# Second feed-forward product and last layer turned feature-major in a four-stage TensorE pipeline

## The chip, the cores and the metric

The kernel runs on one core of a Trainium2 chip. The core has TensorE (PE, matrix products into PSUM, with a weight load, PEld, ahead of each), VectorE (DVE), ScalarE (ACT), GpSimd (POOL) and SyncE (SP, which here only issues DMAs). Each engine runs its own instruction stream in order; they meet by semaphores. The metric is the device time of one execution, in microseconds (us), as the median of several runs. The profile comes from one further execution; its times stand beside it.

## The reference

The input x has 16 sequences of 256 tokens with 128 features, all float32. Four sublayers follow one another, each as x = layernorm(x + sublayer(x)):

1. a recurrent attention with 16 heads of 8 features, a scan over the tokens,
2. a feed-forward network, whose weights are low-rank products,
3. a gated delta rule with 2 heads of 64 features, behind a causal convolution of 4 taps,
4. a product in the Fourier domain, which is linear, plus a bias.

The two that the change touches are

```python
P = jnp.einsum('bsd,dr->bsr', x, U1)
H = jax.nn.gelu(jnp.einsum('bsr,rf->bsf', P, V1) + b1)      # 512 hidden features
Q = jnp.einsum('bsf,fr->bsr', H, U2)
y = jnp.einsum('bsr,rd->bsd', Q, V2) + b2                   # sublayer 2
y = jnp.real(jnp.fft.ifft(jnp.einsum('bnd,do->bno', jnp.fft.fft(x, axis=-1), w), axis=-1)) + bias   # sublayer 4
```

## The kernel before, in words

The kernel first runs the scan of sublayer 1 over all sequences, up to about 470 us. The change leaves that alone, but for one constant and one small load at the very start. Then it works on pairs of sequences: 512 tokens at a time, held feature-major (128 features by 512 tokens) or token-major (four tiles, TILES = 4, of 128 tokens by 128 features). Layernorm needs token-major tiles, because it takes statistics along the free dimension; the products that follow need feature-major input. A transpose is a call of TensorE with the identity, from SBUF to PSUM.

There are 8 pairs and four stages, run as a pipeline: in iteration i (`run`, L393) pair i is in stage *dense*, pair i - 1 in *entry*, i - 2 in *inverse*, i - 3 in *rest*. So there are 11 iterations, 0 to 10, of which 0, 1, 2 and 7 to 10 are unrolled and 3 to 6 run in a loop of two. The stages:

- *dense*: the end of sublayer 1 with its layernorm, the feed-forward, its layernorm, the input product of sublayer 3 (in_mm) and the convolution (conv0 on ScalarE, three taps on VectorE, L937, then the sigmoid L1170 and xp, L948).
- *entry*: products with W_alpha and W_beta (ab_mm), with W_q and W_k (qk_mm), norms, decays, the scans over tokens (L839), the Gram matrices (gram(0), gram(1)) and the weights made of them (L846, weights(0), weights(1)).
- *inverse*: the inverse of the triangular matrices of the delta rule. Its 16 by 16 diagonal blocks go out to DRAM and come back by DMA rearranged (SP, behind weights(1)), VectorE inverts them (base_inverse, L830 and L833, in three parts), they go out and back again, and TensorE doubles the inverse in levels 4, 5 and 6 (a_times_t, t_times_m). VectorE scales the last level's result into TT (L952, semaphore ttf).
- *rest*: the delta rule's outputs: u_chunk(0), r_mm with its copy on VectorE (L855), nr_mm, u_chunk(1), o1_mm; layernorm of sublayer 3; the last layer (sublayer 4) and its layernorm; the store.

The order on every engine is written out by hand in its `body`: the code order is the instruction order. On TensorE the end of an iteration is in_mm, gram(1), t_times_m(6), the last layer, and the next one begins with turn (transposes of x1), u_chunk(0), ab_mm, hidden(0) and hidden(1), qk_mm, r_mm.

Hidden layer and second product: hidden(k) multiplies 128 of the 512 hidden features for all 512 tokens in one 512-column call; ScalarE adds b1 and takes gelu (`hid`). The second product (L1516 to L1521) is token-major: for each tile a it transposes x1b (x1 with b2 added, a second copy that ScalarE makes at L1118) into PSUM and adds four 128-column calls with `hid` as the weights, so residual and bias come from TensorE. VectorE then takes layernorm statistics from that bank (L881, `stats`), and normalises later (L899).

The last layer (L1605 to L1610) is also token-major: the Fourier product is folded into one matrix `wt` ahead of the loop (with the residual's identity, L777). For each tile it runs one call with `ones_row` (1 by 128) as weights and `row`, the bias, as input, and one call with a tile of x3T as weights and `wt`. One call of a float32 product is two instructions in the trace, a transpose is one.

Of the kernel before, what the change touches and what calls it, by code (L numbers as in the profile page):

```python
# [16 lines left out]
ALU = mybir.AluOpType  # L17
# [4 lines left out]
P = 128  # L22
# [86 lines left out]
def layers_kernel(nc, xT, mats, consts, Wf1, Wf2, Wg, Wo1, Wo2, U1t, V1, U2t, V2, cols, rows, out):  # L109
    ctx = ExitStack()  # L110
    with ctx:
# [22 lines left out]
        col = sb("col", [P, 13])  # L134
        row = sb("row", [1, P])
        LNW, CONVB, BA, BB, CONVW, B1, B2 = 0, 1, 2, 3, 4, 8, 12
# [5 lines left out]
        ones_row = sb("ones_row", [1, P])  # L142
# [85 lines left out]
        x1b = carve(PN)  # L228
# [109 lines left out]
        def two(name):  # L338
# [31 lines left out]
            "r_mm rst_ready o1_mm cell_ready tok3 x3_ready tok4").split()}  # L370
# [6 lines left out]
        def load_all(eng):  # L377
            for dst, src in ((C[:], consts), (W[:], mats), (wf1[:], Wf1), (wf2[:], Wf2), (wg[:], Wg),
                             (wo1[:], Wo1), (wo2[:], Wo2), (u1t[:], U1t), (v1[:], V1), (u2t[:], U2t),
                             (v2[:], V2), (col[:], cols), (row[:], rows), (xtb[:], xT)):  # L380
                eng.dma_start(dst, src).then_inc(load_w, 16)
        LOADED = 14 * 16
# [254 lines left out]
        def _(v):  # L637

            v.memset(ones_row[:], 1.0).then_inc(prep, 1)
# [169 lines left out]
            def body(pair, alt, live):  # L809
# [69 lines left out]
                if dense:  # L879
                    v.wait_ge(G["tok2"], n + 1)  # L880
                    stats(n, 1, 0, bank[0])  # L881
                if entry:

                    v.wait_ge(G["a64_mm"], e + 1)
                    for b in range(PAIR):
# [9 lines left out]
                                    bcol[:].unsqueeze(3).to_broadcast([P, TILES, H1, D1]), ALU.mult).then_inc(G["bk_ready"], 1)  # L895
                    scans(0, bank[2])
# [68 lines left out]
        def _(a):  # L965
            a.wait_ge(load_w, LOADED)
            a.wait_ge(prep, 4)
# [126 lines left out]
            def body(pair, alt, live):  # L1094
# [20 lines left out]
                if dense:  # L1115
                    a.wait_ge(ln_tr[0], 2 * n + 1)
                    a.activation(x1T, bank[1][:], ACT.Copy).then_inc(G["x1_ready"], 1)
                    a.activation(x1b, bank[1][:], ACT.Identity, bias=col[:, B2:B2 + 1]).then_inc(G["x1_ready"], 1)  # L1118
# [46 lines left out]
                if dense:  # L1165
                    a.wait_ge(G["in_mm"], n + 1)
                    a.activation(conv.rearrange("p a n -> p (a n)"), bank[1][:], ACT.Identity, bias=col[:, CONVB:CONVB + 1],
                                 scale=col[:, CONVW + TAPS - 1:CONVW + TAPS]).then_inc(G["conv0"], 1)
                    a.wait_ge(G["conv1"], (TAPS - 1) * (n + 1))
# [4 lines left out]
        def _(pe):  # L1174
# [8 lines left out]
            pe.wait_ge(prep, 5)  # L1183
# [222 lines left out]
            def body(pair, alt, live):  # L1406
# [76 lines left out]
                if dense:  # L1483
                    pe.wait_ge(G["x1_ready"], 2 * n + 2)
                    hidden(0)
                    hidden(1)
# [45 lines left out]

# [118 lines left out]
```

## Time and profile before

| what | value |
|---|---|
| median of 3 runs | 1002.68 us (1002.31 to 1005.19) |
| the profiled execution: its time | 995.7 us |
| the profiled execution: span from first to last instruction | 993.9 us |
| TensorE busy | 798.8 us, 80% of the span |
| VectorE busy | 619.7 us, 62% |
| GpSimd busy | 377.9 us, 38% |
| ScalarE busy | 320.8 us, 32% |
| mean granted clock of TensorE | 0.887 of full speed |

Busy time is the union of an engine's instructions; a matmul's end is modelled, so a busy TensorE is not one at its peak. The timelines that follow give, for each merged piece of work, the start and the length in us from the start of the span, the engine, the line of the kernel (L1176 is the helper through which most products go, so their operands tell them apart), what is written from what, and in brackets how long the engine was idle before it and whose result ended that.

### The profile page before, as it was taken

How to read it: one execution, taken by the hardware profiler on the slowest of the kernel's cores; microseconds unless marked ns; L12 is line 12 of the kernel's file. 1: busy time of each engine (PE TensorE's matmuls, PEld its weight loads, DVE VectorE, ACT ScalarE, POOL GpSimd, SP SyncE). 2: the span in 40 equal slices, each digit the busy share in tenths (PEclk: the TensorE clock that was granted, in tenths of full speed). 3: DMA queues.
4: the chain of work that ended last, by engine and by line, in shares of the span. 5: the costliest groups of instructions: out<-in, count | busy, mean ns of one | idle time of the engine just before them, and what ended most of it. 6: DMA issues, size and time to landing. Idle time of an engine off the chain costs nothing.

```text
span 993.9 us, 11680 instructions
## 1 busy us (share of the span) xinstructions
PE 798.8 (80%) x4030; PEld 566.2 (57%) x4030; DVE 619.7 (62%) x1549; ACT 320.8 (32%) x462; POOL 377.9 (38%) x422
## 2 busy tenths in 40 slices
PE   2678888888787988998457888899898989868585
PEld 1434344444356867675245576768585767647463
DVE  0378787777876666663436675757676776656342
ACT  1752434343452340102234333342424323212010
POOL 0376767676768798771002111111111111111000
PEclk9599999999997999997579898989798979879585
DMA  5000000000000000000000000000000000000000
GB/s 193 0 1 0 1 0 1 0 1 0 1 2 0 1 1 1 0 1 1 0 1 1 11 1 11 2 20 4 17 6 16 6 16 6 4 18 4 19 11 11
DMA packets 25224, 9.65 MB, mean 10 GB/s; under 512 B 19521, under 2 KB 24722, under 8 KB 24914
## 3 DMA queue, kind: packets, MB, share of 16 engines
q1 hardware_dynamic: 25170, 8.99, 3.7%
q8 instruction: 27, 0.44, 0.2%
q14 instruction: 27, 0.22, 0.1%
HBM read 5.83 MB, written 3.15 MB: 9 GB/s over the span
## 4 chain that ended last, share of the span: by engine, by line
PE 38%; issue 23%; DVE 19%; POOL 13%; ACT 3%; DMA 2%; SPq 1%; POOLq 0%; DVEq 0%; ACTq 0%
PE bank L1176 24%; PE bank L1302 5%; PE bank L1309 3%; POOL Z L564 3%; DVE S L735 2%; POOL Z L561 2%; DVE Z L727 2%; PE bank L1298 2%; DVE work L794 2%; POOL rn L613 1%; POOL rstdF L606 1%; DVE work L937 1%; PE bank L1305 1%; DMA xtb<-in_xT_dram 1%; DVE work L833 1%
## 5 line engine op out<-in xcount | busy, mean ns | idle before, releaser
L1176 PE MATMUL bank<-work 128*128 128x128 f32 (+4 forms) x1280 | 158.0, 299 | 48.9 <-DVE work L855 14.9
L1176 PEld LDWEIGHTS bank<-work 128*128 128x128 f32 (+2 forms) x1280 | 133.9, 187 | 84.9 <-issue 21.1
L1176 PE MATMUL bank<-work,C 128*128 128x128 f32 (+5 forms) x448 | 157.4, 462 | 18.8 <-DVE work L678 5.7
L1176 PEld LDWEIGHTS bank<-work,C 128*128 128x128 f32 (+1 forms) x448 | 85.0, 207 | 63.8 <-issue 25.0
L561 POOL TENSOR_TENSOR Z<-S,work 128x576 f32<-128x576 f32 x80 | 102.8, 1285 | 48.4 <-DVE S L735 48.2
L1302 PE MATMUL bank<-Z,C 128*128 128x512 f32 x160 | 91.0, 653 | 37.4 <-POOL Z L561 37.4
L735 DVE TENSOR_REDUCE S<-Z 128x64 f32<-128x320 f32 (+1 forms) x176 | 106.9, 608 | 12.6
L606 POOL TENSOR_TENSOR rstdB<-vepsB,halfpow 128x4 f32<-128x4 f32 x16 | 16.1, 1008 | 231.3 <-DVE vepsB L789 231.3
L564 POOL TENSOR_TENSOR Z<-S,work 128x320 f32<-128x320 f32 x96 | 75.4, 785 | 28.9 <-DVE S L735 28.1
L727 DVE TENSOR_TENSOR Z<-bank,work 128x512 f32<-128x512 f32 x80 | 54.9, 687 | 40.5 <-PE bank L1302 40.2
L1309 PE MATMUL bank<-Z,C 128*128 128x256 f32 x192 | 64.7, 419 | 17.2 <-POOL Z L564 15.2
L606 POOL TENSOR_TENSOR rstdF<-vepsF,halfpow 128x4 f32<-128x4 f32 x16 | 16.9, 1054 | 137.6 <-DVE vepsF L789 137.6
L731 DVE TENSOR_TENSOR Z<-bank,work 128x256 f32<-128x256 f32 x96 | 40.6, 423 | 45.1 <-PE bank L1309 43.2
L613 POOL TENSOR_TENSOR rn<-n2m,halfpow 128x16 f32<-128x16 f32 x8 | 23.2, 2900 | 100.0 <-DVE n2m L863 100.0
L1302 PEld LDWEIGHTS bank<-Z,C 128*128 128x128 f32 x160 | 28.3, 196 | 54.0 <-POOL Z L561 51.6
L1298 PE MATMUL bank<-work,C 128*128 128x256 f32 x160 | 52.3, 410 | 0.0
L1176 PE MATMUL bank<-W,work 128*128 128x128 f32 (+1 forms) x256 | 50.8, 322 | 1.4 <-ACT work L1124 1.4
L1176 PEld LDWEIGHTS bank<-W,work 128*128 128x128 f32 x256 | 43.2, 210 | 6.8 <-ACT work L1124 5.3
L1309 PEld LDWEIGHTS bank<-Z,C 128*128 128x128 f32 x192 | 30.4, 199 | 24.6 <-POOL Z L564 24.4
L1305 PEld LDWEIGHTS bank<-work,C 128*128 128x128 f32 x192 | 40.2, 212 | 6.3 <-issue 1.3
L1298 PEld LDWEIGHTS bank<-work,C 128*128 128x128 f32 x160 | 29.7, 198 | 23.8 <-issue 18.5
L1016 ACT ACTIVATE work<-work,C 128x512 f32<-128x512 f32 x40 | 39.3, 1156 | 9.2 <-PE bank L1176 9.2
(179 smaller groups left out, 1444.8 us busy)
## 6 DMA issues: line engine op xcount, KB each, us to landing
xtb<-in_xT_dram SPq DMA_DIRECT2D x1, 2048.0 KB
out_dram<-work SPq DMA_DIRECT2D x8, 256.0 KB, 2.3
C<-in_consts_dram SPq DMA_DIRECT2D x1, 1600.0 KB
blocks<-work SPq DMA_DIRECT2D x64, 8.0 KB, 1.5
work<-blocks SPq DMA_DIRECT2D x64, 8.0 KB, 1.7
W<-in_mats_dram SPq DMA_DIRECT2D x1, 832.0 KB
work<-blocks SPq DMA_DIRECT2D x8, 64.0 KB, 2.2
blocks<-work SPq DMA_DIRECT2D x8, 64.0 KB, 2.0
```

The costliest lines, as they stand in the source:

```text
L561: pool.tensor_tensor(Z4[h][:], S[h][:].unsqueeze(3).to_broadcast([P, BH, D0, RANK + 1]), A4[p][:, ns, :].unsqueeze(2).to_broadcast([P, BH, ...
L564: pool.tensor_tensor(Z[h][:], S[h][:].unsqueeze(3).to_broadcast([P, BH, D0, 5]), A[p][:, k, bs, :].unsqueeze(2).to_broadcast([P, BH, D0, 5 ...
L606: pool.tensor_tensor(rstd[st][:], veps[st][:], halfpow[:, 0:TILES].unsqueeze(2), ALU.pow).then_inc(ln_pow[st], 1)
L727: v.tensor_tensor(z[:, :, :, 0:RANK], bank[h][:].rearrange("p (b v y) -> p b v y", y=RANK, v=D0), B4[p][:, ns, :].unsqueeze(2).to_broadcas ...
L731: v.tensor_tensor(z[:, :, :, 0:4], bank[h][:, 0:4 * BH * D0].rearrange("p (b v y) -> p b v y", y=4, v=D0), B[p][:, k, BH * h:BH * h + BH, ...
L735: v.tensor_reduce(S[h][:], z[:], AX.X, ALU.add).then_inc(s_ready[h], 1)
L1016: a.activation(vm4[p][:, :, r, :].rearrange("p n t -> p t n"), vcs[s % 2].rearrange("p (t q) b -> p t (q b)", t=4), ACT.Copy, scale=K("row ...
L1176: return pe.matmul(o, w, x, start=start, stop=stop)
L1298: nc.tensor.matmul(bank[h][:].rearrange("p (n e y) -> p n e y", e=2, y=4)[:, :, :, 2:4], K("sum8"), vm4[p][:, ns, :, :].rearrange("p b v ( ...
L1302: nc.tensor.matmul(bank[h][:].rearrange("p (n y) -> p n y", y=RANK), K("sum8"), Z4[h][:, :, :, 0:RANK].rearrange("p b v y -> p (b v) y"), ...
L1305: nc.tensor.matmul(bank[h][:, 0:4 * BH * D0].rearrange("p (n y) -> p n y", y=4)[:, :, 2:4], K("sum8"), vm[p][:, k, bs, :, :].rearrange("p ...
L1309: nc.tensor.matmul(bank[h][:, 0:4 * BH * D0], K("sum8"), Z[h][:, :, :, 0:4].rearrange("p b v y -> p (b v) y"), start=False, stop=True, ski ...
```

## The change

The second product becomes feature-major: four 512-column calls, one for each block of 128 hidden features, with `w2` as weights. VectorE adds b2 (now a column of `col`) and x1T to the result and writes `x2f` to SBUF; TensorE transposes it into the same bank, behind v_mm; the statistics move down VectorE's order, from ahead of the decay scans to behind bkt. The copy x1b goes.

The last layer becomes one 512-column call with `wt` as weights, placed ahead of t_times_m(6); ScalarE adds the bias (a column of `col`) and writes it into `cell`, between conv0 and the sigmoid; TensorE transposes it into the same bank behind t_times_m(6). `row`, `ones_row`, their load and memset go.

```diff
 # VectorE
                 if dense:
-                    v.wait_ge(G["tok2"], n + 1)
-                    stats(n, 1, 0, bank[0])
+                    v.wait_ge(G["w2_mm"], n + 1)
+                    v.scalar_tensor_tensor(x2f, bank[0][:], col[:, B2:B2 + 1], x1T, ALU.add, ALU.add).then_inc(G["x2f_ready"], 1)
                 if entry:
...
+                if dense:
+                    v.wait_ge(G["tok2"], n + 1)
+                    stats(n, 1, 0, bank[0])
+                if entry:
                     scans(0, bank[2])
 # ScalarE
                     a.activation(x1T, bank[1][:], ACT.Copy).then_inc(G["x1_ready"], 1)
-                    a.activation(x1b, bank[1][:], ACT.Identity, bias=col[:, B2:B2 + 1]).then_inc(G["x1_ready"], 1)
...
                                  scale=col[:, CONVW + TAPS - 1:CONVW + TAPS]).then_inc(G["conv0"], 1)
+                if rest:
+                    a.wait_ge(G["out_mm"], r + 1)
+                    a.activation(cell, bank[6][:], ACT.Identity, bias=col[:, B3:B3 + 1]).then_inc(G["outf_ready"], 1)
+                if dense:
                     a.wait_ge(G["conv1"], (TAPS - 1) * (n + 1))
                     a.activation(sg, conv.rearrange("p a n -> p (a n)"), ACT.Sigmoid).then_inc(G["sgx"], 1)
 # TensorE
-                    pe.wait_ge(G["x1_ready"], 2 * n + 2)
+                    pe.wait_ge(G["x1_ready"], n + 1)
...
                     pe.wait_ge(G["hid_act"], FB * (n + 1))
-                    for a in range(TILES):
-                        turned(tile(bank[0], a), tile(x1b, a))
-                        for k in range(FB):
-                            x = mm(tile(bank[0], a), tile(hid[:, k, :], a), w2[:, k, :], False, k == FB - 1)
-                    x.then_inc(G["tok2"], 1)
+                    for k in range(FB):
+                        x = mm(bank[0][:], w2[:, k, :], hid[:, k, :], k == 0, k == FB - 1)
+                    x.then_inc(G["w2_mm"], 1)
...
                     x.then_inc(G["v_mm"], 1)
+                if dense:
+                    pe.wait_ge(G["x2f_ready"], n + 1)
+                    for a in range(TILES):
+                        x = pe.transpose(tile(bank[0], a), tile(x2f, a), K("ident"))
+                    x.then_inc(G["tok2"], 1)
+                if entry:
                     pe.wait_ge(G["dec_ready"], PAIR * (e + 1))
...
+                if rest:
+                    pe.wait_ge(G["x3_ready"], r + 1)
+                    mm(bank[6][:], wt[:], x3T).then_inc(G["out_mm"], 1)
                 if inverse:
                     t_times_m(6)
                 if rest:
-                    pe.wait_ge(G["x3_ready"], r + 1)
+                    pe.wait_ge(G["outf_ready"], r + 1)
                     for a in range(TILES):
-                        mm(tile(bank[6], a), ones_row[:], row[:], True, False)
-                        x = mm(tile(bank[6], a), tile(x3T, a), wt[:], False, True)
+                        x = pe.transpose(tile(bank[6], a), tile(cell, a), K("ident"))
                     x.then_inc(G["tok4"], 1)
```

## Rows read from the trace of the kernel before

**Rows 1.** TensorE's timeline at the end of iteration 4.

```profile
699.74 1.62 PE L1176 MATMUL bank<-work 128*64 128x64 f32 x16 [1.54 <-DVE work L943]
701.29 0.79 PE L1176 MATMUL bank<-row,ones_row 1*128 1x128 f32 x2
...
706.94 1.06 PE L1392 MATMUL bank<-C,work 128*128 128x128 f32 x4
707.79 1.81 PE L1176 MATMUL bank<-work 128*128 128x64 f32 x8
```

**Rows 2.** Busy time by stretch: stretch, length, five engines, PEclk, DMA share, GB/s.

```profile
704.00:707.00 3.00, 3.00 (x11) 2.15 (x10) 0.00 (x0) 0.00 (x0) 0.00 (x0) 0.50 0.13 12
```

**Rows 3.** VectorE's timeline around the ends of iterations 3, 4, 5 and 8.

```profile
645.53 1.29 DVE L846 TENSOR_TENSOR work<-bank,work 128x512 f32<-128x512 f32 x2
...
661.18 0.61 DVE L855 COPY work<-bank 64x128 f32<-64x128 f32 x2 [2.36 <-PE bank L1176]
...
700.06 1.29 DVE L846 TENSOR_TENSOR work<-bank,work 128x512 f32<-128x512 f32 x2
...
701.86 0.74 DVE L952 TENSOR_SCALAR work<-bank 64x256 f32<-64x256 f32 x2
...
713.06 0.17 DVE L830 TENSOR_TENSOR work<-work 64x15 f32<-64x15 f32 x1 [1.87 <-issue]
...
715.72 0.61 DVE L855 COPY work<-bank 64x128 f32<-64x128 f32 x2 [0.46 <-PE bank L1176]
...
754.53 1.29 DVE L846 TENSOR_TENSOR work<-bank,work 128x512 f32<-128x512 f32 x2
...
763.38 0.17 DVE L830 TENSOR_TENSOR work<-work 64x15 f32<-64x15 f32 x1 [0.35 <-DMA work<-blocks]
...
912.66 1.29 DVE L846 TENSOR_TENSOR work<-bank,work 128x512 f32<-128x512 f32 x2 [0.44 <-PE bank L1176]
...
923.85 0.60 DVE L855 COPY work<-bank 64x128 f32<-64x128 f32 x2
```

**Rows 4.** Timeline around the second product of iteration 4; hidden of iteration 5.

```profile
666.24 0.28 PE L1180 MATMUL bank<-C,work 128*128 128x128 f32 x1
...
668.21 1.27 DVE L875 TENSOR_TENSOR work<-bank,rn 128x512 f32<-128x512 f32 x2
...
670.26 0.60 PE L1176 MATMUL bank<-work,C 128*128 128x256 f32 x2
...
716.93 1.88 PE L1176 MATMUL bank<-work,w 128*128 128x512 f32 x4
```

**Rows 5.** TensorE's timeline at boundary 2/3 and behind it.

```profile
595.91 1.10 PE L1176 MATMUL bank<-work 128*128 128x64 f32 x8 [1.19 <-DVE work L952]
...
602.16 0.45 PE L1176 MATMUL bank<-work 128*64 128x64 f32 x8
...
606.88 3.62 PE L1176 MATMUL bank<-work,w 128*128 128x512 f32 x4
```

**Rows 6.** ScalarE's timeline in iteration 5.

```profile
713.68 1.28 ACT L1105 ACT_TABLE_LOAD   x1
714.98 1.26 ACT L1105 ACTIVATE work<-bank,col 128x512 f32<-128x512 f32 x2
```

**Rows 7.** Timeline, all engines: the last layer in iterations 9 and 10.

```profile
959.29 0.89 DVE L783 BATCH_NORM_STATS2 statB<-bank 128x6 f32<-128x128 f32 x4 [2.91 <-PE bank L1176]
...
981.16 0.79 PE L1176 MATMUL bank<-row,ones_row 1*128 1x128 f32 x2 [0.69 <-ACT work L1164]
...
987.06 0.89 DVE L783 BATCH_NORM_STATS2 statB<-bank 128x6 f32<-128x128 f32 x4 [7.75 <-PE bank L1176]
```

**Rows 8.** Groups by line and shape: busy us, mean ns, idle before.

```profile
L937 DVE SCALAR_TENSOR_TENSOR work<-bank,col,work 128x510 f32<-128x510 f32 x8 | 5.9, 741 | 1.6 <-ACT work L1167 1.6
```

**Rows 9.** VectorE's timeline: the scans of iterations 1 and 4.

```profile
534.48 2.62 DVE L839 TENSOR_TENSOR_SCAN work<-bank,C 128x128 f32<-128x128 f32 x8
...
676.82 1.37 DVE L839 TENSOR_TENSOR_SCAN work<-bank,C 128x128 f32<-128x128 f32 x4 [1.48 <-PE bank L1176]
```

More of the change, by code:

```diff
@@ L106, with layers_kernel @@
 W_AT = {n: i for i, n in enumerate(W_NAMES)}
-def layers_kernel(nc, xT, mats, consts, Wf1, Wf2, Wg, Wo1, Wo2, U1t, V1, U2t, V2, cols, rows, out):
+def layers_kernel(nc, xT, mats, consts, Wf1, Wf2, Wg, Wo1, Wo2, U1t, V1, U2t, V2, cols, out):
     ctx = ExitStack()
@@ L133, in layers_kernel @@
         v2 = sb("v2", [32, P])
-        col = sb("col", [P, 13])
-        row = sb("row", [1, P])
-        LNW, CONVB, BA, BB, CONVW, B1, B2 = 0, 1, 2, 3, 4, 8, 12
+        col = sb("col", [P, 14])
+        LNW, CONVB, BA, BB, CONVW, B1, B2, B3 = 0, 1, 2, 3, 4, 8, 12, 13
         wgx = sb("wgx", [P, P])
@@ L141, in layers_kernel @@
         dft = sb("dft", [P, 2, P])
-        ones_row = sb("ones_row", [1, P])
         eps = sb("eps", [P, 1])
@@ L227, in layers_kernel @@
         x1T = carve(PN)
-        x1b = carve(PN)
+        x2f = carve(PN)
         hid = carve(FB, PN)
@@ L369, in layers_kernel @@
             "diag_out diag_in base_step dinv_ready dinv_out tt_in tr_mm ti0_ready m1_mm m1_ready x_mm ti_ready tt_ready ttf v_mm bv_ready nr_mm x2s_ready rhs_ready u_mm u_ready "
-            "r_mm rst_ready o1_mm cell_ready tok3 x3_ready tok4").split()}
+            "r_mm rst_ready o1_mm cell_ready w2_mm x2f_ready out_mm outf_ready tok3 x3_ready tok4").split()}
         ln_stat, ln_eps, ln_pow, ln_out, ln_tr = ([sem(f"{n}{x}") for x in "FB"] for n in (
@@ L379, in load_all @@
                              (wo1[:], Wo1), (wo2[:], Wo2), (u1t[:], U1t), (v1[:], V1), (u2t[:], U2t),
-                             (v2[:], V2), (col[:], cols), (row[:], rows), (xtb[:], xT)):
+                             (v2[:], V2), (col[:], cols), (xtb[:], xT)):
                 eng.dma_start(dst, src).then_inc(load_w, 16)
-        LOADED = 14 * 16
+        LOADED = 13 * 16
         GROUPS = 2
@@ L637, in _ @@
         def _(v):
-            v.memset(ones_row[:], 1.0).then_inc(prep, 1)
             v.memset(eps[:], LN_EPS).then_inc(prep, 1)
@@ L966, in _ @@
             a.wait_ge(load_w, LOADED)
-            a.wait_ge(prep, 4)
+            a.wait_ge(prep, 3)
             c3 = lambda x: x.rearrange("p (t b) -> p t b", b=NB)
@@ L1182, in _ @@
             pe.wait_ge(load_w, LOADED)
-            pe.wait_ge(prep, 5)
+            pe.wait_ge(prep, 4)
             pe.wait_ge(rinit, 1)
@@ L1638 @@
                                 A["L1_attn_b_beta"][:, None], A["L1_attn_conv_w"].reshape(P, TAPS),
-                                A["L0_ffn_b1"].reshape(FB, P).T, A["L0_ffn_b2"][:, None]], 1),
-        "rows": A["L1_ffn_bias"][None],
+                                A["L0_ffn_b1"].reshape(FB, P).T, A["L0_ffn_b2"][:, None], A["L1_ffn_bias"][:, None]], 1),
     }
```

## The prediction, before the change was run

> **What bounds the kernel now.** I read the page first, its busy shares and the 40 slices, and then only the second half of the span, since the diff leaves the first stage alone. From about 488 us on, the four-stage pipeline runs 11 iterations (i = 0 to 10) of some 54 us. I then read the timelines of TensorE and VectorE around the end of an iteration, because the larger edit lies there.
>
> At the end of i = 4 TensorE ends gram(1) at 698.20, idles 1.54, then runs t_times_m(6) from 699.74, the 16 instructions of the last layer from 701.29 to 706.94, turn, and u_chunk(0) of the next iteration at 707.79 [rows 1]. The last layer takes 5.65 us, 0.71 us a call: the granted clock in that stretch is 0.50, that is 1.2 GHz [rows 2]. It fell around 700, after the idle time ahead of t_times_m(6), and it comes back some ten us later.
>
> VectorE's timeline shows what waits for this. weights(1) (L846) ends at 700.06 + 1.29 = 701.35; I call that point W. The base inverse (L830) starts at 713.06 and the copy of r_mm's result (L855) at 715.72, after waiting for TensorE [rows 3]. From L855 to the next W it is 40.1 us almost to the tenth (661.18 to 701.35, 715.72 to 755.82). So an iteration is W to L855 plus 40.1, and L855 stands 14.36, 14.37, 13.12, 14.56, 12.40 and 9.90 us behind W at the six boundaries 3/4 to 8/9 (first, second and last shown). That interval is where the last layer sits, and it is TensorE's chain: L855 waited for it there, 2.36 us in one row.
>
> **The last layer.** Removed: eight calls between t_times_m(6) and turn, 5.65 us at the lower clock. Added: one 512-column call before t_times_m(6), one activation, four transposes after it. The call costs 0.94 (two of that shape take 1.88 [rows 4]) and goes into TensorE's idle time between gram(1)'s end (698.20) and 699.74; x3T, which it waits for, is copied before in_mm runs, so nothing queued behind it, t_times_m(6) first, is held up at 2.4 GHz; at 1.2 GHz it takes 1.81 (two take 3.62 [rows 5]) and t_times_m(6) slips by about 0.3. Four transposes take 0.85 at 1.2 GHz (706.94 to 707.79), half of it at 2.4.
>
> On ScalarE the bias activation stands between conv0 and the sigmoid. Behind its wait are the sigmoid's table load, the sigmoid, and with them xp on VectorE and the TTF scaling (L952). The load is placed directly ahead of the function that needs it, so it no longer runs while ScalarE waits for the convolution. In time: call done 699.2, activation 0.63 (two take 1.26), load 1.28, sigmoid 0.63 [rows 6]: 701.8. xp started right behind W, at 701.35, so it starts 0.5 later, and L952, which ended at 702.60 [rows 3], ends at 703.1 = W + 1.75. u_chunk(0) waits for that, and no longer for the last layer: 703.1 instead of 707.79.
>
> The load's row is 1.28 and the next activation starts 0.02 us behind it [rows 6]. The Trainium skill (ScalarE: Activation LUTs, What ACT_TABLE_LOAD costs) puts a drain of about 1.38 us beside a load of about 1.28. The load agrees with this trace, the drain does not show in it; by the page u_chunk(0) would start at W + 3.1 and the five boundaries would give back up to 3 us between them.
>
> What is late next. From u_chunk(0) to r_mm's end TensorE needs 6.7 at 2.4 GHz (595.91 to 602.61, in the boundary 2/3 that has no last layer [rows 5]): W + 8.5. VectorE cannot follow: the base inverse needs the diagonal blocks, written out and read back by DMA behind W. Where it waited for them it started 7.56 behind W (755.82 to 763.38 [rows 3]), and its first five steps take 2.20 (713.06 to 715.72 less the wait of 0.46): L855 at W + 9.8 at the earliest. Statistics and normalisation of the last layer (about 4 us behind L952) end at W + 6, inside that wait. If the lower clock holds from 700 to 710 as before, the 6.9 us from 703.1 on do 3.45 of that work, the other 3.25 end near 713.3, and L855 follows at W + 12.05. Between 9.8 and 12.05 I take 10.9, the middle: the gap that the clock fell after is half filled, but a new one opens while u_chunk(0) waits for L952. Gain: 68.81 - 5 x 10.9 = 14.3 us (8.6 to 19.8). At 8/9, with its 9.90, nothing.
>
> In i = 9 the same block made VectorE wait 2.91 [rows 7]; between 0 and 2.9 I take 1.5, since L952 and the activation are next. In i = 10 the block is the path itself, 981.16 to 987.06, 5.90 us at 1.2 GHz [rows 7]. After: call 1.81, activation 0.63 with 0.3 for two hand-overs, transposes 1.06: 3.8, a gain of 2.1.
>
> **The second product.** Before: 16 calls and 4 transposes, 666.24 to 670.26, 4.02 us. After: four 512-column calls, 3.76 [rows 4], and four transposes behind v_mm, 0.43. Nothing is saved in columns: a group of four 128-column calls with its transpose takes 4.02 / 4 = 1.0, one 512-column call 0.94. a64_mm starts 0.26 earlier (kqt_ready allows 0.78, since L875 ends at 669.48 [rows 4]), the transposes give 0.43 back. Added on VectorE: one scalar_tensor_tensor from PSUM, 0.74 [rows 8], ahead of the scans; the statistics (0.89 as at 987.06, about 1.4 with their aggregation) move behind bkt. In i = 3 to 7 VectorE idled 1.48 ahead of the second group of scans, since o1_mm lies between the two products that feed them [rows 9]; the 1.4 go there. From -0.4 to +0.2 each, I take -0.2: -1.0. In i = 1 and 2 there is no such gap (eight scans run in one piece, 2.62 [rows 9]), so the statistics delay them: +1.4 and, with a DMA wait of TensorE behind, +0.9. In i = 0 product, addition, transposes and statistics stand in a row: +1.1 (0.74, 0.43, two hand-overs, less 0.26), less the second copy of x1 that goes (0.6): +0.5. Sum: +1.8 (0 to 3.5). The second copy hides behind ab_mm elsewhere; ones_row, its memset and one load go at the start, behind far longer loads: 0.
>
> **Sum.** -14.3 - 1.5 - 2.1 + 1.8 = -16.1 us on the profiled execution of 995.7 (span 993.9): 979.6. The runs shown have a median of 1002.68, 7 us above it; I carry the difference over: **986.6 us**. Less than about 0.3% (3 us) cannot be told from no change.
>
> **Rivals.**
> B. TensorE keeps 2.4 GHz across the boundaries; the DMA alone holds L855, at W + 9.8. For it: boundary 2/3 stayed at full clock. -19.8 - 2.9 - 2.1 + 0 = -24.8: 977.9. Against: it has no last layer in it, and the other five all fell to the lower level.
> C. The clock falls as before, L855 at W + 12.05: -8.6 - 0 - 2.1 + 1.8 = -8.9: 993.8.
> E. No change: the moved statistics cost 1.45 in each of i = 1 to 7 (+10.2) and +0.5 in i = 0, on top of C's -10.7: 1002.7. Against it: the wait of 1.48.
> D. Slower: the clock falls at the boundary and stays low until the second product is done. Then hidden(2) and (3) cost 1.74 more (3.62 against 1.88), of which some 0.8 is not slack, and the second product with its transposes 8.1 instead of 4.0: +4.7 an iteration, five times, against C's gain: -8.9 + 23.5 = +14.6: 1017.3. It decides from 1.8 an iteration, that is when the lower clock covers about 40% of this. For it: i = 3 ran hidden(2) and (3) at 1.2 GHz [rows 5]; against: it had recovered by the second product there.
> P. A 512-column call could be much cheaper by the column than 128-column ones; then the second product ends as early as kqt_ready lets a64_mm start, 0.78 earlier instead of 0.2 in five iterations: 983.7. The rows above (1.0 against 0.94) speak against it. The Trainium skill has such a rule (TensorE: Matmul & The Clock Gate, Back-to-back issue gap: sustained about 81 ns at 128 columns, 131 at 512); no row here shows that ratio.
>
> **Numbers.** A (forecast) 0.48, B 0.16, C 0.18, P 0.02, E 0.07, D 0.09. Faster by over 0.3%: A, B, C, P = 0.84; same 0.07; slower 0.09. The range runs from B's 977.9, a little below for its rounding, to past C's 993.8: 977 to 997.
>
> **What would show it.** Right: TensorE's 512-column call of the last layer stands between gram(1) and t_times_m(6); u_chunk(0) starts near W + 1.8; VectorE's base inverse is released by a DMA near W + 7.6; L855 lies between W + 9.8 and W + 12; L855 to the next W stays at 40. Wrong: t_times_m(6) held up by the new call by more than 0.5; xp more than 1 us behind W; the second scans no longer waiting and ending later in i = 3 to 7; the granted clock at 0.5 in the second product.

## The result

The changed kernel takes 974.29 us, the median of four runs (973.59 to 977.19). The kernel before takes 1002.49, also of four runs (1001.14 to 1005.19). The ratio is 0.9745, with a 95% interval of 0.9706 to 0.9784: 28.2 us less. The prediction had the direction and said 986.6, with 977 as the lower end of its range; the time lies below that.

The profiled execution of the changed kernel took 974.96 us (span 973.2), that of before 995.7 (span 993.9). Between these two traces there are 20.7 us. The other 7.5 come from where the profiled executions stand: that of before was 6.8 us quicker than its median, that of the change 0.7 slower.

The page after: busy time by engine, and the granted TensorE clock in 40 slices of the span.

```profile
PE 769.3 (79%) x3758; PEld 524.6 (54%) x3758; DVE 627.3 (64%) x1556; ACT 321.7 (33%) x462; POOL 378.6 (39%) x422
PEclk9789999999997999999678798999999999979595
```

TensorE is busy 29.5 us less than before (798.8), VectorE 7.6 us more (619.7), and the mean granted clock is 0.910 instead of 0.887.

TensorE's timeline at the end of iteration 4 (start, length, engine, line, operation, tiles and shapes, count; in brackets the idle time ahead and what ended it). It answers to [rows 1] and [rows 4]. Helper lines moved: L1176 is now L1180, L1392 is L1396.

```profile
697.27 1.13 PE L1180 MATMUL bank<-work 64*128 64x256 f32 x8 [1.36 <-DVE work L843]
698.34 1.12 PE L1180 MATMUL bank<-work,wt 128*128 128x512 f32 x2
699.95 1.15 PE L1180 MATMUL bank<-work 128*64 128x64 f32 x16 [0.49 <-DVE work L944]
701.02 0.66 PE L1618 MATMUL bank<-C,work 128*128 128x128 f32 x4
701.52 0.60 PE L1396 MATMUL bank<-C,work 128*128 128x128 f32 x4
703.57 1.10 PE L1180 MATMUL bank<-work 128*128 128x64 f32 x8 [1.45 <-DVE work L953]
...
712.01 0.71 PE L1180 MATMUL bank<-work 128*128 128x128 f32 x4 [1.74 <-DVE work L852]
712.56 3.54 PE L1180 MATMUL bank<-work,w 128*128 128x512 f32 x4
...
716.88 3.70 PE L1180 MATMUL bank<-work,w 128*128 128x512 f32 x8
```

The last layer's call stands right behind gram(1) and fills the idle time of 1.54 that [rows 1] shows ahead of t_times_m(6); what is left there, 0.49, is a wait for VectorE's copy. Eight calls and 5.65 us have become one call and four transposes. The clock did not fall in this stretch, as the windows say (stretch, length, busy us of PE, PEld, DVE, ACT and POOL with counts, granted clock, DMA share, GB/s), which answer to [rows 2]:

```profile
699.00:704.00 5.00, 3.06 (x30) 2.29 (x28) 4.33 (x11) 3.20 (x4) 0.00 (x0) 1.00 0.06 5
704.00:707.00 3.00, 3.00 (x13) 1.71 (x12) 1.79 (x11) 0.90 (x2) 1.01 (x1) 1.00 0.15 14
712.00:717.00 5.00, 4.99 (x17) 2.84 (x18) 4.52 (x17) 1.37 (x2) 2.13 (x1) 0.66 0.00 0
701.56:711.56 10.00, 7.26 (x38) 4.48 (x35) 6.08 (x28) 6.60 (x11) 1.01 (x1) 1.00 0.19 41
```

It falls later, after the 1.74 us for which r_mm's successor waited for VectorE: hidden(2) and (3) take 3.54 instead of 1.88. That costs nothing here: L852 to the next W is 40.20, where it was 40.10. VectorE's timeline of the same boundary, then that of the scans in iteration 5 and in iteration 1, answers to [rows 3] and [rows 9] (L846 is L843, L855 is L852, L952 is L953, L839 is L836):

```profile
700.27 1.29 DVE L843 TENSOR_TENSOR work<-bank,work 128x512 f32<-128x512 f32 x2
702.16 0.69 DVE L949 TENSOR_TENSOR work<-work 128x512 f32<-128x512 f32 x1 [0.61 <-ACT work L1174]
702.77 0.74 DVE L953 TENSOR_SCALAR work<-bank 64x256 f32<-64x256 f32 x2
...
709.23 0.17 DVE L827 TENSOR_TENSOR work<-work 64x15 f32<-64x15 f32 x1 [1.80 <-DMA work<-blocks]
...
711.35 0.60 DVE L852 COPY work<-bank 64x128 f32<-64x128 f32 x2
...
727.00 1.37 DVE L836 TENSOR_TENSOR_SCAN work<-bank,C 128x128 f32<-128x128 f32 x4 [0.16 <-PE bank L1180]
...
536.78 0.88 DVE L780 BATCH_NORM_STATS2 statF<-bank 128x6 f32<-128x128 f32 x4
...
538.20 2.62 DVE L836 TENSOR_TENSOR_SCAN work<-bank,C 128x128 f32<-128x128 f32 x8
```

W is 701.56. The base inverse starts 7.67 behind it and is released by the DMA that reads the diagonal blocks back; L852 starts at W + 9.79 and no longer waits for TensorE. ScalarE and SP of the same stretch, answering to [rows 6]:

```profile
699.50 0.69 ACT L1171 ACTIVATE work<-bank,col 128x512 f32<-128x512 f32 x1 [2.77 <-PE bank L1180]
700.21 1.28 ACT L1174 ACT_TABLE_LOAD   x1
701.50 0.63 ACT L1174 ACTIVATE work<-work 128x512 f32<-128x512 f32 x1
...
701.72 3.84 SPq L491 DMA_DIRECT2D blocks<-work  x8
...
706.67 0.54 SPq L493 DMA_DIRECT2D work<-blocks  x1
```

Over the six boundaries 3/4 to 8/9 the r_mm copy stands 11.10, 9.79, 9.72, 10.09, 9.03 and 9.19 us behind W, where it stood at 14.36, 14.37, 13.12, 14.56, 12.40 and 9.90. The first five sum to 49.73 instead of 68.81.

Where the 20.7 us between the traces are, by the same two VectorE lines: five boundaries -19.1; boundary 8/9 -0.7; i = 9 (from that copy to the next one) -2.65; i = 10 and the end (from there to the last normalisation) -1.9; i = 0 to 2 +4.9; the rest of i = 2 to 8, outside the boundaries 3/4 to 8/9, -2.9; and +1.6 because the first stage, the same code in both, ended later (its last output reaches VectorE's first pipeline statistics at 485.51 instead of 483.88; in the other traces it comes between 482.9 and 486.2, in w2_only's at 490.4).

### The profile page after: what moved, and what is told of

It is laid out like the page before. It is cut to its first block, busy times and chain, and to the rows that moved or that the text cites. A ratio compares the mean times of both kernels' runs of the same rounds, so it can differ in the third digit from the quotient of the medians.

```text
span 973.2 us, 11144 instructions
## 1 busy us (share of the span) xinstructions
PE 769.3 (79%) x3758; PEld 524.6 (54%) x3758; DVE 627.3 (64%) x1556; ACT 321.7 (33%) x462; POOL 378.6 (39%) x422
## 4 chain that ended last, share of the span: by engine, by line
PE 36%; issue 22%; DVE 20%; POOL 13%; ACT 3%; DMA 3%; SPq 2%; POOLq 0%; DVEq 0%; ACTq 0%
PE bank L1180 22%; PE bank L1306 5%; POOL Z L562 3%; PE bank L1313 3%; DVE S L732 2%; POOL Z L559 2%; DVE Z L724 2%; PE bank L1302 2%; DVE work L791 2%; POOL rn L611 1%; POOL rstdF L604 1%; SPq L491 1%; DVE work L843 1%; DMA work<-blocks 1%; DVE work L830 1%
## 5 line engine op out<-in xcount | busy, mean ns | idle before, releaser
L1180 PE MATMUL bank<-work 128*128 128x128 f32 (+4 forms) x1280 | 153.9, 294 | 52.8 <-DVE work L852 18.5
L1180 PEld LDWEIGHTS bank<-work 128*128 128x128 f32 (+2 forms) x1280 | 128.9, 181 | 93.7 <-issue 22.2
L1180 PE MATMUL bank<-work,C 128*128 128x128 f32 (+5 forms) x448 | 156.3, 460 | 19.5 <-DVE work L675 7.0
L1180 PEld LDWEIGHTS bank<-work,C 128*128 128x128 f32 (+1 forms) x448 | 85.2, 204 | 67.7 <-issue 28.1
L604 POOL TENSOR_TENSOR rstdB<-vepsB,halfpow 128x4 f32<-128x4 f32 x16 | 16.1, 1009 | 194.0 <-DVE vepsB L786 194.0
L1180 PE MATMUL bank<-work,w 128*128 128x512 f32 x128 | 66.4, 657 | 3.5 <-ACT work L1106 2.8
L1180 PE MATMUL bank<-W,work 128*128 128x128 f32 (+1 forms) x256 | 52.1, 328 | 1.4 <-ACT work L1124 1.4
L1180 PEld LDWEIGHTS bank<-W,work 128*128 128x128 f32 x256 | 44.3, 215 | 6.8 <-ACT work L1124 5.0
L1180 PEld LDWEIGHTS bank<-work,w 128*128 128x128 f32 x128 | 25.5, 210 | 35.1 <-issue 25.7
L1309 PEld LDWEIGHTS bank<-work,C 128*128 128x128 f32 x192 | 40.3, 212 | 6.1 <-issue 1.3
```

The source lines that it names most:

```text
L604: pool.tensor_tensor(rstd[st][:], veps[st][:], halfpow[:, 0:TILES].unsqueeze(2), ALU.pow).then_inc(ln_pow[st], 1)
L1180: return pe.matmul(o, w, x, start=start, stop=stop)
L1309: nc.tensor.matmul(bank[h][:, 0:4 * BH * D0].rearrange("p (n y) -> p n y", y=4)[:, :, 2:4], K("sum8"), vm[p][:, k, bs, :, :].rearrange("p ...
```

## Experiments

Two theories stood against each other. **First:** what the change removes is time that TensorE spends at the lower clock in the one-row and 128-column calls at the boundary. **Rival:** it removes instructions and columns, at whatever clock, or the gain is in the second product. All diffs are against the kernel before unless another is named; "before" ran beside each group (medians 1000.4 to 1001.6).

**control: the kernel before again, unchanged.**

> The kernel before, unchanged, for the spread of its runs and a second trace. Theory 1 (clock): the profiled execution of before, 995.7 us at a mean granted clock of 0.887, was one with little time at 1.2 GHz; its timed runs lie 1001 to 1005 because the clock falls for longer at the iteration ends, so over the runs the time falls as the mean granted clock rises, some 2 us or more for each 0.01, and a trace of a run above 1000 us shows W to L855 longer than 14.4 us at several boundaries. Theory 2 (offset): a run and a profiled run differ by something outside the pipeline, about 7 us, whatever the clock; then the boundaries are as in the first trace. Ratio 1.00 by both.

Measured: median 1001.52 (12 runs, 995.53 to 1005.08), ratio 1.003 [0.9999, 1.006]; the 23 runs of before beside it reach from 991.58 to 1008.07. Its profiled execution took 1003.27. The windows of W to W + 10 at boundary 4/5, and VectorE's copy there, behind a W of 704.22:

```profile
704.22:714.22 10.00, 10.00 (x30) 7.11 (x31) 4.05 (x17) 1.56 (x3) 1.01 (x1) 0.50 0.10 14
...
718.69 0.61 DVE L855 COPY work<-bank 64x128 f32<-64x128 f32 x2 [1.29 <-PE bank L1176]
```

The five intervals are 15.61, 14.47, 14.50, 14.49 and 14.98, together 74.05 where the first trace had 68.81: 5.2 of the 7.6 us between the two executions of one program. Another 3.4 lie between the W of i = 1 and that of i = 2 (48.4 here, 45.0 in the first trace), and smaller differences go the other way. Cutting the stretch from W - 2 to W + 16 into microseconds, TensorE was at 1.2 GHz for 57.6 of the 90 us of these five boundaries, against 44.4 in the first trace and 14.1 after the change. So the time before the change is not one number with an offset; the interval that the change touches varies by itself. Two traces show this for two executions. For single runs the mean granted clock of the whole span does not tell the order (control's quickest run, 995.53, had 0.882, its slowest, 1005.08, had 0.886), so that this is all of their spread is not shown.

**last_only and w2_only: each half of the change alone** (the hunks of the last layer, L1169 to L1172, L1610 to L1618 and the bias column; and the hunks of the second product, with x2f, the moved statistics and the transposes).

> Only the last layer is changed (one 512-column call ahead of t_times_m(6), bias on ScalarE, four transposes); the second product stays token-major. Theory 1: nearly all of the gain is here. By the trace after, the second product's part cost 4.9 us in iterations 0 to 2 and gave 2.5 back later, so this kernel is about 2 us faster than the whole change: 970 to 974 us, ratio 0.968 to 0.972. Rival: the part of the gain that the forecast missed (12 us) is the second product's; then this kernel stays near 985 us, ratio 0.983.

> Only the second product is changed (four 512-column calls, addition on VectorE, transposes, statistics behind bkt); the last layer stays token-major. Theory 1: +4.9 in iterations 0 to 2, -2.5 in 3 to 7, so 1003 to 1006 us, ratio 1.000 to 1.004. Rival (512-column calls and the copy saved are the missing gain): 990 us, ratio 0.988.

Measured: last_only 975.91 (6 runs, 975.23 to 976.78), 0.976 [0.9714, 0.9807]; w2_only 1000.71 (12 runs, 988.13 to 1006.77), 0.9977 [0.9936, 1.0019]. Nearly all of the gain is the last layer's, though last_only lies above the 970 to 974 expected of it and w2_only below its 1003. The second product's interval holds 1.

**nobias: the four one-row bias calls left out.**

```diff
-    mm(tile(bank[6], a), ones_row[:], row[:], True, False)
-    x = mm(tile(bank[6], a), tile(x3T, a), wt[:], False, True)
+    x = mm(tile(bank[6], a), tile(x3T, a), wt[:])
```

> The kernel before with the last layer's four bias calls left out (the output lacks the last bias): four 128-column calls behind t_times_m(6), no other change. In the trace before, each of the eight calls costs 0.42 us at 2.4 GHz, twice what the same shape costs in the second product (0.22). If that is the alternation of one-row and 128-row weights, the block falls to 0.9 us at 2.4 GHz or 1.8 at 1.2, not to half (1.7 and 2.8). Theory 1 (clock): the fall ahead of the block stays, u_chunk(0) to r_mm stays slow, L855 comes 11 to 13 us behind W: 982 to 992 us. Theory 2 (work removed): L855 comes 9.8 behind W as after the change: 974 to 979 us.

Measured: 971.4 (970.72 to 972.65), 0.9709 [0.9665, 0.9752], below even the lower of the expectations, and a little below the changed kernel. Four calls of about 0.7 us at seven places that matter would be some 20 us; 29 went. TensorE's block at boundary 4/5:

```profile
700.83 1.77 PE L1176 MATMUL bank<-wt,work 128*128 128x128 f32 x8
```

The next call, turn, starts at 702.44: the block takes 1.61 us instead of 5.65 [rows 1], most of it still at 1.2 GHz. So the four calls that stay became quicker, too.

**fullbias: the same eight calls at the same place, the bias calls with 128-row operands instead of one-row ones.**

```diff
-    mm(tile(bank[6], a), ones_row[:], row[:], True, False)
+    mm(tile(bank[6], a), K("mean"), row[:], True, False)   # row: the bias in all 128 rows
```

> The kernel before with the bias call's one-row operands replaced by 128-row ones (weights: the matrix of 1/128, input: the bias in every row); same eight calls, same place, same result. Without the bias calls the kernel took 971 us, and the clock came back right behind the last layer; with them it stays at 1.2 GHz for ten us. Theory 1 (the one-row calls are what costs: each switch between one-row and 128-row weights is paid, and the clock does not come back while they run): eight calls of about 0.22 us at 2.4 GHz, 1.8 us a block, 3.5 at 1.2; L855 near W + 10; 971 to 980 us. Theory 2 (it is the number of calls behind t_times_m(6)): half of the block is gone only where the calls are gone; 990 to 1000 us.

Measured: 980.65 (975.2 to 985.07), 0.9789 [0.9732, 0.9846], just past the 980 at which the first theory's range ended. Only the bias calls' operands differ, and some 70% of nobias's gain is there. TensorE's timeline, and the window from its W of 701.44:

```profile
699.84 1.97 PE L1176 MATMUL bank<-work 128*64 128x64 f32 x16 [1.54 <-DVE work L943]
...
702.32 0.64 PE L1176 MATMUL bank<-wt,work 128*128 128x128 f32 x2
702.75 0.63 PE L1176 MATMUL bank<-row,C 128*128 128x128 f32 x2
...
701.44:711.44 10.00, 10.00 (x46) 7.84 (x45) 4.06 (x18) 4.04 (x7) 1.01 (x1) 0.78 0.17 35
```

At half the clock these calls follow each other every 0.43 us (702.32 to 702.75); the one-row pairs of [rows 1] took 0.71 a call at the same clock. And the clock was back by u_chunk(0), some 6 us after its fall instead of ten.

**gapbias: the bias as one 512-column product of 128-row operands in the idle time ahead of t_times_m(6), then four 128-column calls added to it.** ScalarE, VectorE and the second product are as before.

```diff
+    pe.wait_ge(G["x3_ready"], r + 1)
+    mm(bank[6][:].rearrange("p (a c) -> p a c", c=P), K("mean"),
+       row[:].unsqueeze(1).to_broadcast([P, TILES, P]), True, False)
 ...                                        # t_times_m(6)
-    mm(tile(bank[6], a), ones_row[:], row[:], True, False)
-    x = mm(tile(bank[6], a), tile(x3T, a), wt[:], False, True)
+    x = mm(tile(bank[6], a), tile(x3T, a), wt[:], False, a == TILES - 1)
```

> The kernel before with one bias product for all four tiles (512 columns, 128-row operands) ahead of t_times_m(6), in TensorE's idle time, and the four 128-column calls of the last layer added to it behind t_times_m(6); ScalarE and VectorE as before, second product as before. Theory 1: no one-row call, the idle time filled, no activation and no late table load in ScalarE's queue: the boundary is held by the DMA, L855 9.0 to 10 us behind W, 969 to 974 us, some 2 us below the change. Rival (the four calls of 128 columns on the path cost more than four transposes): 975 to 978 us.

Measured: 976.01 (971.56 to 981.95), 0.9751 [0.9706, 0.9796], above the 969 to 974 that I had expected of it and inside the rival's 975 to 978. It equals the change without a feature-major product, an activation or a transpose. Its four 128-column calls and its 512-column call:

```profile
698.36 1.13 PE L1176 MATMUL bank<-row,C 128*128 128x512 f32 x2
699.97 1.15 PE L1176 MATMUL bank<-work 128*64 128x64 f32 x16 [0.49 <-DVE work L943]
701.05 1.16 PE L1176 MATMUL bank<-wt,work 128*128 128x128 f32 x8
```

So four 128-column calls (1.16) cost what one 512-column call costs (1.13).

**fill: the kernel before, with the last layer's 512-column product computed ahead of t_times_m(6) and not used.** The eight calls stay.

```diff
+    pe.wait_ge(G["x3_ready"], r + 1)
+    mm(bank[6][:], wt[:], x3T)
 ...                                        # t_times_m(6), then the eight calls
```

> The kernel before with one call more: the last layer's 512-column product is also issued ahead of t_times_m(6), as in the change, but its result is not used and the eight calls stay. Theory 1 (the clock falls because TensorE idles ahead of t_times_m(6), and the call that fills that idle time holds it): although TensorE has 0.9 us more to do at each of 8 boundaries, the block runs at 2.4 GHz in most of them, 3.3 us in place of 5.1 to 5.7, and u_chunk(0) to r_mm too: 4 to 15 us faster, ratio 0.985 to 0.996. Theory 2 (the gain is the work removed and its place in the order, the clock only follows): 0 to 2 us slower, ratio 1.000 to 1.002.

Measured: 988.76 (984.51 to 991.59), 0.9891 [0.984, 0.9942]. Work that nobody needs makes the kernel 11 us faster. The window is from its W of 697.74:

```profile
694.52 1.12 PE L1176 MATMUL bank<-work,wt 128*128 128x512 f32 x2
...
697.21 0.48 PE L1176 MATMUL bank<-row,ones_row 1*128 1x128 f32 x2
697.62 0.49 PE L1176 MATMUL bank<-wt,work 128*128 128x128 f32 x2
...
697.74:707.74 10.00, 9.74 (x50) 6.47 (x50) 4.98 (x23) 5.47 (x9) 1.01 (x1) 1.00 0.19 41
```

The clock stays at 2.4 GHz through the boundary; over the five boundaries the lower clock takes 10.2 us instead of 44 to 58. And the one-row calls take 0.41 each at the full clock (697.21 to 697.62), as long as fullbias's calls at half of it.

**late and late2: the changed kernel with the 512-column call put behind t_times_m(6), so that the idle time stays; late2 also moves ScalarE's bias activation behind the sigmoid.**

```diff
-    pe.wait_ge(G["x3_ready"], r + 1)
-    mm(bank[6][:], wt[:], x3T).then_inc(G["out_mm"], 1)
 ...                                        # t_times_m(6)
+    pe.wait_ge(G["x3_ready"], r + 1)
+    mm(bank[6][:], wt[:], x3T).then_inc(G["out_mm"], 1)
```

> The changed kernel with the last layer's 512-column call moved from ahead of t_times_m(6) to behind it; nothing else. TensorE's idle time ahead of t_times_m(6) is empty again, and call, bias and transposes stand in a row behind it. Theory 1 (the call's place holds the clock): the clock falls to 1.2 GHz in most boundaries as in the kernel before, u_chunk(0) to r_mm runs slow, L855 comes 12 to 14 us behind W, and the kernel takes 985 to 995 us. Theory 2 (it is the eight calls that are gone, whatever the place): the chain behind t_times_m(6) is 1.8 us longer, part of it in the wait for the diagonal blocks: 975 to 982 us.

Measured: 999.54 (997.69 to 1002.25), 0.9986 [0.9963, 1.0008]. All of the gain was gone, more than the 985 to 995 that the first theory gave, which asked for a further cause. The rows are of TensorE, ScalarE and VectorE at boundary 4/5, then the window from its W of 703.75:

```profile
704.04 2.08 PE L1180 MATMUL bank<-work,wt 128*128 128x512 f32 x2
706.90 1.12 PE L1617 MATMUL bank<-C,work 128*128 128x128 f32 x4 [0.78 <-ACT work L1171]
...
710.23 1.97 PE L1180 MATMUL bank<-work 128*128 128x64 f32 x8 [1.36 <-DVE work L953]
...
706.16 0.69 ACT L1171 ACTIVATE work<-bank,col 128x512 f32<-128x512 f32 x1 [7.24 <-PE bank L1180]
706.86 1.28 ACT L1174 ACT_TABLE_LOAD   x1
...
708.82 0.69 DVE L949 TENSOR_TENSOR work<-work 128x512 f32<-128x512 f32 x1 [5.07 <-ACT work L1174]
...
703.75:713.75 10.00, 7.87 (x24) 4.79 (x23) 3.72 (x17) 3.58 (x5) 1.01 (x1) 0.50 0.09 13
```

The bias activation waits for the later call, and the sigmoid with its table load, queued behind it on ScalarE, waits with it: xp starts 5.07 late, the TTF scaling behind it, and u_chunk(0) at W + 6.5 instead of W + 2.0. That is the queue which the prediction priced at half a microsecond; there it was covered by the early call. late2 takes this away and leaves the idle time:

> The changed kernel with the 512-column call behind t_times_m(6), as in the run late, and ScalarE's bias activation behind the sigmoid, so that the convolution's chain no longer waits for it. In late the sigmoid waited for that call and VectorE waited 4.9 us for ScalarE at the boundary. Theory 1 (that queue was most of late's loss): u_chunk(0) starts near W + 4 in place of W + 6.3, and the kernel takes 976 to 986 us. Theory 2 (the empty idle time ahead of t_times_m(6) and the clock that falls there were the loss): it stays at 990 to 1000 us.

Measured: 974.67 (972.8 to 978.01), 0.9746 [0.9695, 0.9796]: the change's own time, a little below the 976 to 986 of the first theory.

```profile
696.35 1.15 PE L1179 MATMUL bank<-work 128*64 128x64 f32 x16 [1.54 <-DVE work L944]
697.43 1.12 PE L1179 MATMUL bank<-work,wt 128*128 128x512 f32 x2
...
697.96:707.96 10.00, 8.29 (x42) 4.97 (x40) 5.56 (x26) 6.36 (x10) 1.01 (x1) 1.00 0.19 41
```

The idle time of 1.54 is back, and at this boundary the clock stays up all the same, as it does at 5/6 and 7/8; at 3/4 and 6/7 it fell for 3.4 us each. With this the simple form of the first theory fell: filling the idle time is not by itself what the change lives on. The time at 1.2 GHz from W - 2 to W + 16, summed over the five boundaries of each trace from the granted clock of one-microsecond windows, puts the kernels side by side:

| | idle time of 1.54 stays | a 512-column call in it |
|---|---|---|
| one-row bias calls | before 44.4, control 57.6 | fill 10.2 |
| 128-row bias calls, or none | fullbias 27.5, nobias 27.3, late2 9.1 | after 14.1, last_only 14.9, gapbias 14.7 |

late, with TensorE waiting 0.78 and 1.36 more behind its call, has 57.1. In these traces either of the two alone, idle time or one-row calls, goes with 9 to 28 low microseconds, neither with 14 to 15, both together with 44 to 58. late shows that one-row calls are not needed for it, and boundary 2/3 does, too. It has the idle time of 1.54, but no last layer, and stayed at 2.4 GHz until W + 10 in the first trace [rows 5]; in the traces of nobias, gapbias, last_only and split the clock was low there for 10.2 us, and after the change for 6.8. This is u_chunk(0) there after the change, 1.97 us where [rows 5] has 1.10:

```profile
602.43 1.97 PE L1180 MATMUL bank<-work 128*128 128x64 f32 x8 [0.28 <-DVE work L953]
```

So the table says what went together with a low clock in single executions; it is no rule for when the clock falls.

**split, split_last and gapsplit: the new bound.** The diagonal blocks go out in eight DMAs that SP issues one after the other, 3.84 us. Here ScalarE issues four of them behind the sigmoid: in the changed kernel (split), in last_only (split_last) and in gapbias (gapsplit).

```diff
 # SP
-    for q in range(DIAG):
+    for q in range(0, DIAG, 2):
 # ScalarE, behind the sigmoid
+    a.wait_ge(G["ap_ready"], SOLVES // 2 * (e + 1))
+    for q in range(1, DIAG, 2):
+        a.dma_start(...).then_inc(G["diag_out"], 16)
```

> The changed kernel with four of the eight DMAs that write the diagonal blocks issued by ScalarE behind the sigmoid, the other four by SP; same transfers. In the trace after, the base inverse starts at W + 6.9 to 9.0, released by a DMA, and L855 follows 2.1 later without a wait on TensorE. Theory 1 (the boundary is now held by that round trip, of which the issue on one queue is 3.8 us): the base inverse starts 1.5 to 2 us earlier, L855 stops at TensorE's r_mm near W + 8.7: 0.5 to 1.2 us at each of seven boundaries, 967 to 971 us. Rival (TensorE's chain is as long): no change, 973 to 976 us.

> As the run before it, with the second product as in the original kernel (token-major), that is, last layer changed and DMA issue split. If the second product's part is worth nothing, this kernel takes what the split changed kernel takes, within 2 us; if its losses in iterations 0 to 2 outweigh, it is 2 to 4 us faster than that, if its gains in 3 to 7 do, 2 to 4 us slower.

> As the run before it, with half of the DMAs that write the diagonal blocks issued by ScalarE. Theory 1: the split is worth what it was on the changed kernel (974.3 to 966.5) and on the one with the last layer alone (975.9 to 965.4): 8 to 10 us, so 960 to 965 us, the fastest of all. Rival (ScalarE's activation was no burden and the four calls of 128 columns are now on the path, since the DMA no longer hides them): 965 to 969 us.

Measured: split 966.51 (965.08 to 968.05), 0.9658 [0.9625, 0.9691], just below the 967 to 971 expected; split_last 965.37 (964.22 to 966.03), 0.9647 [0.9615, 0.9679]; gapsplit **959.03** (957.62 to 961.38), 0.958 [0.9543, 0.9617], below the 960 to 965 expected. In gapsplit, at boundary 4/5 (W of 692.60) the two queues, and at 5/6 (W of 741.97) VectorE:

```profile
692.76 1.86 SPq L493 DMA_DIRECT2D blocks<-work  x4
692.77 1.92 ACTq L1176 DMA_DIRECT2D blocks<-work  x4
695.89 0.55 SPq L495 DMA_DIRECT2D work<-blocks  x1
...
747.79 0.17 DVE L830 TENSOR_TENSOR work<-work 64x15 f32<-64x15 f32 x1 [0.67 <-DMA work<-blocks]
...
750.02 0.61 DVE L855 COPY work<-bank 64x128 f32<-64x128 f32 x2
```

The reading back is issued 3.3 us behind W, where the changed kernel has 5.1, the base inverse starts 5.8 behind it at 5/6 instead of 7.6, and the copy stands at W + 8.05. Where the changed kernel's copy waited for the DMA alone, this pays: gapsplit's five intervals sum to 42.06, gapbias's to 48.58; another 3.3 us lie at boundary 2/3, where gapbias's trace had the lower clock and gapsplit's did not, and 2.1 in i = 0 to 2. In split the five sum to 46.90, against 49.73 after the change: with its later u_chunk(0) the copy waits for TensorE again at 5/6, 6/7 and 7/8, and the rest of its 8 us is spread over the other stages, two of them in i = 0 to 2. At two of its boundaries, 3/4 and 4/5, the base inverse still began 7.7 to 7.8 behind W. At 4/5 the loop of two turns, and VectorE was idle for 1.82 us ahead of the base inverse there without waiting for anything that the profile shows; it was so at this boundary for 1.99 in gapsplit, 1.92 in control and 1.87 before [rows 3]. So in the changed kernel two limits fall together at 4/5, and the split did not move that one. At 3/4 the reading back was issued 5.3 us behind the first write, at 4/5 3.1; why is not shown. gapsplit is faster than both kernels of the comparison.

## Why the prediction was wrong

**What held.** The bound was read from the right place: it is the interval from W to the r_mm copy. Its new shape came as the working says: the call directly behind gram(1), t_times_m(6) not held up by it; xp 0.61 behind its old place (0.5 was worked out); u_chunk(0) at W + 2.0 (1.75); the base inverse released by a DMA at all six boundaries, 6.9 to 9.0 behind W (7.6); L852 to the next W between 38.7 and 40.2 (40; the kernel before has 38.3 to 40.2). The wait of 1.48 ahead of the second scans [rows 9] is 0.16 now, so the moved statistics went into it as said, and rival E fell with that.

**The step that failed first: 10.9 for the copy.** The working has 9.8 if TensorE stays at 2.4 GHz and 12.05 if the clock falls, and takes the middle, since "a new one opens while u_chunk(0) waits for L952". That new gap is there (1.45 us in front of u_chunk(0) at 4/5), and the clock did not fall in it: 1.00 from 699 to 707. Of the five boundaries it fell between that gap and the copy at 3/4 alone, from W + 3.7 to W + 7.1, and there, too, the copy waited for the base inverse, which the DMA released at W + 8.97, and not for TensorE. The five intervals average 9.95, close to rival B's 9.8. The term of -14.3 measured -19.1. The rows had evidence for B: boundary 2/3 has such a gap, too (1.19, [rows 5]), and stayed at the full clock. I held against it that it has no last layer, when it was the form of that last layer which the change removes. But this evidence was weaker than it looked, as the clock did fall at 2/3 after the change (under late2). In late2, with the old gap restored and a further one of 0.78 behind it, the clock stayed up at 4/5 as well.

**The step that cost more: carrying 7 us over.** 995.7 less 16.1 is 979.6; to this I added the 7 us by which the runs' median lay above the profiled execution, as if they were a fixed cost that the profile leaves out. They were not. Of the twelve kernels above some profiled runs lay above their median (control 1003.27 against 1001.52) and some below (fill 984.88 against 988.76), and the changed kernel's is 0.7 above. The 995.7 was a quick execution of a kernel that varies, and what varies is in good part the interval that the change replaces: 68.81 in that trace, 74.05 in control's. A term that is the difference between a varying interval and a fixed one should be written by its end, W + 9.8, and the sum then gives the time after; the saving against the median is larger than against a quick execution. Without the carrying-over the same sum ends at 979.6, and rival B's at 970.9; the changed kernel's profiled execution took 974.96. The lower end of the range, 977, is B's sum with the same 7 us in it, and so the time fell below it.

**Smaller terms.** i = 9 gave 2.65 (1.5 was taken, 0 to 2.9 stood as bounds): in the new trace VectorE waits 0.17 for the transposes there, where it had waited 2.91 [rows 7]. i = 10 gave 1.9 (2.1); its call took 2.07 where 1.81 was taken, its transposes 1.11 (1.06). This is the end after, answering to [rows 7]:

```profile
962.33 2.07 PE L1180 MATMUL bank<-work,wt 128*128 128x512 f32 x2 [0.69 <-ACT work L1164]
...
965.18 1.11 PE L1618 MATMUL bank<-C,work 128*128 128x128 f32 x4 [0.78 <-ACT work L1171]
```

Between the two traces the stretches outside the boundaries 3/4 to 8/9, where the second product lies, came to +4.9 in i = 0 to 2 (+2.8 was said) and -2.9 behind them (-1.0): +2.0 in sum, where +1.8 stood. That the sums agree is luck in part. From the W of i = 1 to that of i = 2 the first trace took 45.0 us; those of control, fill, fullbias, nobias, gapbias and last_only, with the same code there, took 47.3 to 48.4. Against these six, the four traces with the new second product and the old DMA issue (after, w2_only, late, late2) are some 3 us longer up to the W of i = 1, and 1 to 3 shorter from there to the W of i = 2. In iteration 1 the rows above show the place: the statistics stand directly ahead of the eight scans, which start at 538.20. w2_only's interval of the ratio holds 1, so a cost of 2 us is neither confirmed nor excluded by times.

**The table load and the wide call.** The load of the sigmoid's table takes 1.28 (700.21), the sigmoid starts 0.01 behind its end, and u_chunk(0) came at W + 2.0. The drain of about 1.38 us that the Trainium skill puts beside a load (ScalarE: Activation LUTs, What ACT_TABLE_LOAD costs) does not show here either; with it W + 3.1 was worked out. Four 128-column calls take 1.16 us and one 512-column call 1.13, both in gapbias at the full clock: rival P fell by these rows. By the Trainium skill (TensorE: Matmul & The Clock Gate, Back-to-back issue gap) a 512-column call sustains about 131 ns where four of 128 columns take about 81 each; these rows do not show that ratio.

**What the cause is.** Shown: the last layer's edit alone carries the gain (last_only); most of that is the form of the one-row bias calls (nobias leaves them out, fullbias changes nothing else); the boundaries ran at 1.2 GHz for 44 to 58 us before and for 14 after, of which 11 lie later than W + 10, where hidden(2) and (3) run. Two things make these calls dear: they and the 128-row calls between them take some 1.7 times what 128-row calls alone take at the same clock, and with the idle time ahead of them they went with the lower clock (the table under late2). fill, which keeps the calls and holds the clock, is 11 us faster than before; gapbias, which has a call in the idle time as well and no one-row calls, 25. Not shown: why the clock comes back so late behind them, and why it fell ahead of t_times_m(6) at 4/5 in nobias and fullbias (1.97 us there) and not in late2 (1.15), behind the same idle time of 1.54. Nor is it shown whether the single row is what costs, or the change between one-row and 128-row operands, as no run has one-row calls alone.

## What to carry to other kernels

Look at the form of the small calls in a chain on TensorE before their number: a bias added by one-row products slowed these and their neighbours to 1.7 times the time of 128-row calls here, and the same bias from 128-row operands, in one call put into idle time, equalled a rewrite of the layer. When a change replaces an interval that varies between executions by one that a fixed wait ends, work out where the new interval ends and add up the time after from there; do not subtract from one profiled execution and carry its distance to the median along. Of a wait added on an in-order engine, price what is queued behind it for the case that its cover goes: late lost the whole gain, and late2 got it back by moving the activation that waits.

## What the runs showed of the hardware

A pair of calls, one-row and 128-row, takes 0.83 us at 2.4 GHz (fill, 697.21 to 698.04 in steps of 0.41) and 1.41 at 1.2 GHz ([rows 1], 5.65 us for four), while two 128-row calls of the same 128 columns take 0.86 at 1.2 GHz (fullbias, 702.32 to 703.18) and 0.50 at 2.4 (gapbias, half of the 0.99 from its first call at 701.05 to turn at 702.04). The 128-row call next to a one-row call is as slow as that call itself. Where the clock fell ahead of these calls or in them at boundary 4/5, it came back behind u_chunk(0) with one-row operands (before, control), by u_chunk(0) with 128-row ones (fullbias) and by turn without them (nobias); but in late, which has no such calls, it came back behind u_chunk(0) as well.

Eight small DMAs on one queue take 3.84 us to issue, four on each of two queues 1.9: this was worth 8 to 17 us of the whole (split against the change, gapsplit against gapbias), since in the kernels without it, the change and gapbias, the base inverse was released by their round trip at every boundary.
